# Mixture-of-experts stage: 39 sorted slots of 128 rows with whole experts resident, and 68 weight tiles turned beside the experts

## The edit

Slots are 128 rows, sorted by expert, 39 of them, each with a looked-up expert. All eight chunks of one expert's weights (16 MB) stay at fixed places in SBUF; between slots each chunk is fetched again by an indirect DMA whose index is out of bounds where the expert stays the same, so that it moves nothing; the two bias rows are fetched in the same way. The weights of experts 1 to 7 (112 DMAs instead of 64) are cast in HBM: one or two per query step through the whole of attention, 8 behind it and the last 16 behind the scatter of the routing. Expert 0 is loaded and cast straight into SBUF during routing. In the first product the rows are now the stationary operand and the weights stream 512 wide; the result is biased by VectorE, goes through gelu on ScalarE, is turned by TensorE (4 transposes a chunk) and copied by VectorE before the second product. All 68 weight tiles of layer 1 are turned beside the experts, one every 4 chunks. Buffers of attention move into the array that later holds the expert.

```diff
...
-    w1s = nc.dram_tensor("w1s", [NE * 8 * 128, 4096], BF16, kind="Internal").ap()
-    w2s = nc.dram_tensor("w2s", [NE * 8 * 128, 4096], BF16, kind="Internal").ap()
+    w1s = nc.dram_tensor("w1s", [(NE - 1) * 8 * 128, 4096], BF16, kind="Internal").ap()
+    w2s = nc.dram_tensor("w2s", [(NE - 1) * 8 * 128, 4096], BF16, kind="Internal").ap()
     xs = nc.dram_tensor("xs", [NSLOT * SLOT, D], BF16, kind="Internal").ap()
...
-        with nc.sbuf_tensor("AXA", [128, 16 * 1024], F32) as AXA:
+        with nc.sbuf_tensor("BIG", [128, 32 * 1024], F32) as BIG:
+            AXA = BIG[:, 16384:32768]
+            st["BIG"] = BIG
             st["AX"] = AXA
-            st["AXb"] = AXA[:].bitcast(BF16)
+            st["AXb"] = AXA.bitcast(BF16)
...
-NWA = 44
-NWH = 24
+NWA = 0
+NWH = 68
...
-                for i in range(2 * NSLOT):
+                for i in range(NSLOT):
...
-                    if Q >= 0:
-                        if Q < 8 * NPRE:
-                            for i in range(2 * Q, 2 * Q + 2):
-                                w_cast(K, gp, st, i)
+                    for i in casts_at(Q):
+                        w_cast(K, gp, st, i)
...
+                for i in casts_at(NQ):
+                    w_cast(K, gp, st, i)
 
...
-SLOT = 256
+SLOT = 128
 RMAX = 2048
-NSLOT = 23
-NDYN = NSLOT - NE
-NRING = 5
-NPRE = 4
-NDIR = NE - NPRE
-
-
-def slot_expert(s):
-    return NPRE + s if s < NDIR else s - NDIR
+NSLOT = 39
+SKIP = 65536.0
+CASTS = 7 * 16
+CAST_ROUTE = 16
...
-    e, q, two = i // 16, (i // 2) % 8, i % 2
-    r0 = (e * 8 + q) * 128
+    e, q, two = 1 + i // 16, (i // 2) % 8, i % 2
+    r0 = ((e - 1) * 8 + q) * 128
...
+def w_group(k):
+
+    return 4 * k + 2 if NWT - NWA > 36 else 8 * k + 9
+
+
+def casts_at(Q):
+
+    if Q < 0:
+        return range(max(0, Q + 8), max(0, Q + 9))
+    if Q < NH * 4:
+        first = 8 + Q + Q // 4
+        return range(first, first + (2 if Q % 4 == 3 else 1))
+    return range(8 + NH * 4 + NH, CASTS - CAST_ROUTE)
 
 
...
+        WB = st["BIG"][:].bitcast(BF16)
+        w1r = lambda n: WB[:, n * 8192:n * 8192 + 4096]
+        w2r = lambda n: WB[:, n * 8192 + 4096:(n + 1) * 8192]
+        BB = SB("bb", 5120, F32)
...
+        def w_direct(gp, n, two):
+            dst = (w1r, w2r)[two](n).rearrange("p (c f) -> p c f", c=(8, 4)[two])
+            gp.dma_start(out=dst, in_=w_f32(st, 0, n, two)).then_inc(S["v%d%d" % (two + 1, n)], 16)
 
...
+                step(v.tensor_tensor(v3(SE, NSLOT), OI[:, 0:7].unsqueeze(1).broadcast_to([128, NSLOT, 7]), v3(SI, NSLOT), op=ALU.is_lt))
+                step(v.reduce_sum(ES, v3(SE, NSLOT), axis=AXX))
+                step(v.tensor_tensor(ES1[:, 1:NSLOT], ES[:, 1:NSLOT], ES[:, 0:NSLOT - 1], op=ALU.subtract))
+                step(v.memset(ES1[:, 0:1], 1.0))
+                step(v.tensor_scalar(SKF, ES1, -SKIP, SKIP, op0=ALU.mult, op1=ALU.add))
+                step(v.scalar_tensor_tensor(ES1, ES, 1024.0, SKF, op0=ALU.mult, op1=ALU.add))
+                step(v.tensor_tensor(v3(WF, NSLOT), ES1.unsqueeze(2).broadcast_to([128, NSLOT, 8]), PN.unsqueeze(1).broadcast_to([128, NSLOT, 8]), op=ALU.add))
+                step(v.tensor_copy(WU, WF))
...
-                    wdirect(gp, c)
-                    if c < 2:
-                        gp.dma_start(out=whst(c), in_=wt_source(inp, WT_HH + c)).then_inc(S["whl%d" % c], 16)
-                for n in range(2, NWH):
-                    gp.wait_ge(S["wht"], n - 1)
-                    gp.dma_start(out=whst(n), in_=wt_source(inp, WT_HH + n)).then_inc(S["whl%d" % (n % 2)], 16)
+                for n in range(4):
+                    for two in range(2):
+                        w_direct(gp, n, two)
+                for i in range(4):
+                    gp.wait_ge(S["ln"], 4 * i + 4)
+                    gp.wait_ge(S["xpk%d" % i], 64)
+                    for two in range(2):
+                        w_direct(gp, 4 + i, two)
                 gp.wait_ge(S["tab"], N_POS)
-                gp.wait_ge(S["zrd"], 16 * 46)
+                gp.wait_ge(S["zrd"], 16 * NSLOT)
                 for t in range(TT):
                     for k in range(2):
                         gp.indirect_dma_start(
                             out=xs, out_offset=IOA(ap=POSU[:, 2 * t + k:2 * t + k + 1], axis=0),
                             in_=lnb(t), in_offset=None).then_inc(S["sc"], 16)
+                for i in range(CASTS - CAST_ROUTE, CASTS):
+                    w_cast(K, gp, st, i)
...
+                last_w, last_f, last_p = [gp.alloc_register("last_" + nm) for nm in ("w", "f", "p")]
+                gp.reg_mov(last_w, (NE - 1) * 1024 - 1)
+                gp.reg_mov(last_f, 2 * NE - 1)
+                gp.reg_mov(last_p, NE - 1)
+
+                def first_weights(u, n):
+                    gp.wait_ge(S["fc"], 8 * (u - 1) + n + 1)
+                    gp.indirect_dma_start(out=w1r(n), out_offset=None, in_=w1s,
+                                          in_offset=IOA(ap=wu(u, n), axis=0), bounds_check=last_w,
+                                          oob_is_err=False).then_inc(S["v1%d" % n], 16)
+
+                def second_weights(u, n):
+                    gp.wait_ge(S["pj"], 8 * (u - 1) + n + 1)
+                    gp.indirect_dma_start(out=w2r(n), out_offset=None, in_=w2s,
+                                          in_offset=IOA(ap=wu(u, n), axis=0), bounds_check=last_w,
+                                          oob_is_err=False).then_inc(S["v2%d" % n], 16)
+
...
+                for e in range(1, NE):
+                    gp.wait_ge(K.sem("WCAST%d" % e), 16 * 16)
+                for k in range(8 * (NSLOT - 1) + 5):
+                    u, n = k // 8 + 1, k % 8
+                    for t in range(NWT - NWA):
+                        if max(w_group(t) - 6, 0) == k:
+                            wh_load(t)
+                    if u < NSLOT:
+                        first_weights(u, n)
+                        if n == 5:
+                            first_bias(u, 0)
+                    if n == 1 and u >= 2:
+                        first_bias(u - 1, 1)
+                    if n == 4 and u >= 2:
+                        second_bias(u - 1)
+                    if 2 <= k < 8 * (NSLOT - 1) + 2:
+                        second_weights((k - 2) // 8 + 1, (k - 2) % 8)
 
...
-                def fc(c):
-                    s = c // 8
-                    wring(te, 1, c)
-                    if c % 8 == 0:
-                        te.wait_ge(S["xte"], 2 * (s + 1))
-                    for g in range(2):
-                        if 2 * c + g >= 2:
-                            te.wait_ge(S["ge"], 2 * c + g - 1)
-                        for jj in range(2):
-                            for dc in range(8):
-                                f0 = dc * 512 + (2 * g + jj) * 128
-                                ins = te.matmul(ps_a[:, g, jj * 256:(jj + 1) * 256], w1r(c)[:, f0:f0 + 128],
-                                                xst(s, dc), start=(dc == 0), stop=(dc == 7))
-                        ins.then_inc(S["fc"], 1)
-
-                def pj(c):
-                    s, q = c // 8, c % 8
-                    wring(te, 2, c)
-                    te.wait_ge(S["ge"], 2 * (c + 1))
-                    if q == 0 and s >= 1:
-                        te.wait_ge(S["ye"], 4 * s)
+                def whtrans(k):
+                    te.wait_ge(S["whl%d" % (k % 2)], 16 * (k // 2 + 1))
+                    te.wait_ge(S["xte"], (w_group(k) + 11) // 8)
+                    if k >= 1:
+                        te.wait_ge(S["whe"], k)
+                    for c in range(8):
+                        ins = te.transpose(ps_x[:, c, :], whst(k)[:, c * 128:(c + 1) * 128], IDN[:])
+                    ins.then_inc(S["wht"], 1)
+
+                def xtrans(u):
+                    te.wait_ge(S["xg%d" % (u % 2)], 16 * (u // 2 + 1))
+                    if u >= 1:
+                        te.wait_ge(S["xte"], u)
+                    before = len([k for k in range(NWT - NWA) if w_group(k) < 8 * u - 4])
+                    if before:
+                        te.wait_ge(S["whe"], before)
+                    for c in range(8):
+                        ins = te.transpose(ps_x[:, c, :], xg(u)[:, c * 128:(c + 1) * 128], IDN[:])
+                    ins.then_inc(S["xtp"], 1)
+
+                def first(g):
+                    u, n = g // 8, g % 8
+                    if n == 0:
+                        te.wait_ge(S["xte"], u + 1)
+                    te.wait_ge(S["v1%d" % n], 16 * (u + 1))
+                    if g >= 2:
+                        te.wait_ge(S["ad"], g - 1)
+                    for c in range(8):
+                        ins = te.matmul(ps_f[:, g % 2, :], xt(u)[:, c * 128:(c + 1) * 128],
+                                        w1r(n)[:, c * 512:(c + 1) * 512], start=(c == 0), stop=(c == 7))
+                    ins.then_inc(S["fc"], 1)
+
+                def turn(g):
+                    te.wait_ge(S["ge"], g + 1)
```

(151 more changed lines are left out.)

368 lines of the change are left out of this document (112 added, 256 removed), and 4 rows, old and new, of the table E.

## The computation

```python
x = x + L0_attn(layernorm(x))                 # 16 heads of 64, rope, full softmax
# L0_ffn: 8 experts, each row goes to its top 2
logits = xf @ router_w.T
topk_probs, topk_idx = top_k(softmax(logits), 2)
topk_probs = topk_probs / sum(topk_probs)
h   = gelu_new(einsum('nc,ech->neh', xf, w_fc) + b_fc)     # w_fc   8 x 1024 x 4096
out = einsum('neh,ehc->nec', h, w_proj) + b_proj           # w_proj 8 x 4096 x 1024
y   = einsum('nec,ne->nc', out, combine)
x = x + y
x = x + L1_attn(layernorm(x))                 # weights are used transposed: x @ Wq.T ...
x = x + L1_ffn(layernorm(x))                  # 64 slots; Wih.T, Whh.T of a GRU step
```

## Baseline

| what | value |
|---|---|
| three timed runs, us | 4157.27, 4436.29, 4422.2 (median 4422.2) |
| span of the profiled execution, us | 4162.6 (cores: 4127.6 to 4162.6) |
| busy, of the span | PE 68%, ACT 31%, DVE 29%, GpSimd 19% |
| granted clock, mean of the core | 0.821 |

### Its profile

The page is one execution under the profiler, slowest core; times in us unless marked ns, Lnnn a source line. Parts: engine busy times, 40 slices in busy tenths (PEclk is TensorE's granted clock), DMA queues, the critical chain, the costliest instruction groups (busy, mean ns, idle before and its releaser), DMA issues. The chain is left out here.

```text
span 4162.6 us, 51266 instructions; the slowest of 8 cores (4127.6 to 4162.6 us)
## 1 busy us (share of the span) xinstructions
PE 2850.9 (68%) x17566; PEld 1536.5 (37%) x17566; DVE 1190.5 (29%) x2253; ACT 1275.3 (31%) x1793; POOL 793.1 (19%) x998
## 2 busy tenths in 40 slices
PE   6864373888742154344489999999997367877763
PEld 3421131333321132222256666666664122222242
DVE  6552251666432200000000000000000675333443
ACT  1563362777302110000022222222221034655410
POOL 3432131332110310010000233323332211000000
PEclk9986686999875576766799999999998678887775
DMA  5799999906858499999899999999996632001167
GB/s 133 169 116 105 113 108 110 106 1 134 191 126 145 123 242 203 208 207 204 200 316 334 314 333 331 331 330 327 327 327 216 212 102 64 9 26 51 56 155 218
DMA packets 259678, 762.06 MB, mean 183 GB/s; under 512 B 18768, under 2 KB 105504, under 8 KB 212328
## 3 DMA queue, kind: packets, MB, share of 16 engines
q0 software_dynamic: 174592, 486.67, 55.3%
q1 hardware_dynamic: 84840, 272.11, 19.9%
HBM read 761.43 MB, written 230.16 MB: 238 GB/s over the span
## 5 line engine op out<-in xcount | busy, mean ns | idle before, releaser
L1206 PE MATMUL m_pa<-m_xst,m_ring 128*128 128x256 bf16 x5888 | 739.8, 289 | 359.5 <-DMA m_ring<-L_ffn_w_fc 328.1
L1206 PEld LDWEIGHTS m_pa<-m_xst,m_ring 128*128 128x128 bf16 x5888 | 605.9, 103 | 509.6 <-issue 381.3
L1246 ACT ACTIVATE m_mix<-m_pa,m_b1s 128x256 bf16<-128x256 f32 x736 | 308.4, 470 | 1411.6 <-PE m_pa L1206 1352.0
L573 ACT ACTIVATE AXA<-a_psc,a_sma 128x1024 bf16<-128x1024 f32 x512 | 551.0, 1114 | 404.6 <-PE a_psc L479 389.5
L1219 PE MATMUL m_py<-m_ring,m_mix 128*128 128x512 bf16 x2944 | 665.3, 379 | 0.0
L1219 PEld LDWEIGHTS m_py<-m_ring,m_mix 128*128 128x128 bf16 x2944 | 287.1, 98 | 307.9
L1682 ACT ACTIVATE b_pt<-b_psc,b_sm 128x1024 bf16<-128x1024 f32 (+1 forms) x320 | 305.8, 984 | 162.1 <-PE b_psc L1600 156.2
L492 PE MATMUL a_pcx<-AXA,a_vx 128*128 128x512 bf16 x1024 | 327.7, 403 | 0.0
L1293 DVE TENSOR_TENSOR m_mix<-m_py,m_mix 128x512 f32<-128x512 f32 x92 | 57.1, 684 | 945.7 <-PE m_py L1219 945.7
L1615 PE MATMUL b_pcx<-b_pt,b_vx 128*128 128x512 bf16 (+3 forms) x640 | 210.3, 409 | 79.4 <-DVE b_sums L1822 48.2
L1275 DVE COPY m_xst<-m_pt 128x1024 bf16<-128x1024 bf16 x46 | 29.7, 687 | 698.5 <-PE m_pt L1192 698.5
(11 more groups left out here) (370 smaller groups left out, 2750.0 us busy)
## 6 DMA issues: line engine op xcount, KB each, us to landing
w1s<-L_ffn_w_fc POOLq DMA_DIRECT2D x32, 1024.0 KB, 62.4
w2s<-L_ffn_w_proj POOLq DMA_DIRECT2D x32, 1024.0 KB, 71.9
m_ring<-L_ffn_w_fc POOLq DMA_DIRECT2D x32, 1024.0 KB
m_ring<-L_ffn_w_proj POOLq DMA_DIRECT2D x32, 1024.0 KB
w1s<-m_ring SPq DMA_DIRECT2D x32, 1024.0 KB, 11.1
w2s<-m_ring SPq DMA_DIRECT2D x32, 1024.0 KB, 11.7
m_ring<-w1s SPq DMA_DIRECT2D x32, 1024.0 KB, 23.5
m_ring<-w2s SPq DMA_DIRECT2D x32, 1024.0 KB, 21.8
```

What stands on the lines that cost most here:

```text
L573: s.activation(pt(U), ps_sc[:, U % 2, :], AF.Exp, bias=negm(p)[:, hh:hh + 1], scale=0.125).then_inc(S["ex"], 1)
L1206: ins = te.matmul(ps_a[:, g, jj * 256:(jj + 1) * 256], w1r(c)[:, f0:f0 + 128], xst(s, dc), start=(dc == 0), stop=(dc == 7))
L1246: ins = s.activation(hb(c)[:, j * 256:(j + 1) * 256], ps_a[:, g, jj * 256:(jj + 1) * 256], AF.Gelu_apprx_tanh, bias=SB1S[:, 32 * (sl % 2) ...
```

## On the chip

Change in run time: -8.7%.

The changed kernel takes 3802.98 us (median; 3782.54 to 3830.11), 0.9135 of the time before, with a 95% interval of 0.9072 to 0.9199. The profiled execution took 3830.11 us, with a span of 3828.5 us on the slowest core.

The account below looks back on a forecast made before the run. The prediction took casts to bound attention, DMA the early experts and TensorE the late ones. Casts landing at 1530, plus 1225 of chunks and 105 of expert changes, gave 2860; with layer 1's 955, 3815 us, range 3640 to 3980.

Parts of the forecast that it names:

- 112 casts at 10.5 to 11.1 us, landing near 1530 us: Before the experts: 112 casts need 1180 to 1240 us of DMA and, with start, expert 0 and routing holes, land near 1530.
- Attention ends earlier, its casts being spread out: Attention: it ends earlier with casts spread out, but the gain is swallowed by the cast queue; no size given.
- Slot 0 waits for the casts, since the first tile load stands behind that wait: Start of the experts: slot 0 still waits for the casts, near 1530 us, the first tile load standing behind that wait.
- 3.93 us a chunk, 1225 us in all: Experts: 312 chunks remain, each streaming 8192 product columns, 512 of turns and about 380 of transposes, at 3.93 us: 1225 us.
- An exchange costs 15 us, 105 us in all: Seven expert changes: 16 MB takes 50 us where a slot takes 31, priced at 15 us each after pipelining, 105 us.
- 1330: Experts' stage from 1530 to 2860 us: 1225 us of chunks plus 105 us of expert changes.
- The 955 us that layer 1 was to keep: Layer 1, after the experts end at 2860 us: unchanged at 955 us, giving the sum of 3815 us.
- Gathers out of bounds may cost like real ones: Experts, strongest rival: 39 slots take 50 us each, 1950 us, end near 4435 us; chance of slower 0.05.

## Looking back

### Why the prediction was right

The main cause of the measured 0.9135 is that all expert weights but one are already bfloat16 when the experts start, while attention pays far less for the casts than at the old rate. TensorE is busy for eight to nine tenths from 1499 us on (165 of 200 us after 1800 us). Before, the experts started at 1468 us but were held by float32 loads and stores until 2080 us, with TensorE busy 84 of 200 us. This wait of TensorE for float32 weights, between 1400 and 2080 us of the kernel before, is gone:

```profile
PE m_pa L1206 <- DMA m_ring<-L_ffn_w_fc: 328.1, 27, 19.7
```

It takes two parts together. Casting seven experts on the old kernel at the old rate of two per query step changed nothing (ratio 0.999): attention's last exponential moved from 1112 to 1450 us. Leaving out the tile turns alone gave about 2 per cent, and the new timetable of the casts alone about 2 per cent. The new timetable with the tile turns left out gave 0.938 (0.926 to 0.950), on the old 256-row slots, and started the experts at 1525 us.

The step from 0.938 to 0.9135 comes with the small slots. Part of it is that the 0.938 kernel stored 68 tiles of zeros beside its experts at a DMA share of 0.99, which held TensorE to 172 of 200 us; its experts took 1447 us. At equal rows (46 slots of 128) the new form of the experts took 1529 us on core 5 and 1649 us on the slowest core, against 1374 to 1393 us in the old form with seven experts cast, so chunk for chunk it is the slower one (ratio of the kernel 0.976). The seven fewer slots, which slots of 128 rows allow, give that back and a little more: the changed kernel's experts took 1379 us on the slowest core and 1311 to 1332 us on six of the eight, with all tiles turned in them. What the form gives is room: with whole experts resident the DMA share falls from 0.99 to 0.27 between exchanges, and the 68 tiles are turned there at about 0.9 us for two (a slot of 30.8 us with tiles, 29.9 without).

Point by point, with the profiled execution at 3828 us and 3815 us predicted:

- "112 casts at 10.5 to 11.1 us, landing near 1530 us": right within 37 us. They landed at 1493 us, and the experts started at 1499.
- "Attention ends earlier, its casts being spread out": right, 941 instead of 1112 us. It was not seen that this needs the tile turns gone: with the same timetable on the old slots, and the tile turns in place, it ended at 1188 us.
- "Slot 0 waits for the casts, since the first tile load stands behind that wait": slot 0 did wait, but another wait came first. The barrier held all engines: GpSimd sat in it for 157.5 us, from its last cast issue at 1332.6 us. With the last 16 casts issued behind the barrier, and the tiles turned eight chunks later, TensorE started at 1351 us. No gain was seen in the time (ratio 0.9151, interval 0.9079 to 0.9224), since TensorE then stood 142.8 us behind slot 0 until the casts had landed, some 14 us later than before when counted from the end of routing. The Trainium skill, DMA: Bandwidth & Descriptors, section "SWDGE vs HWDGE vs iDMA", says that a cast during a DMA is possible only from GpSimd. That fits here: every cast, tile load and gather shares this one issuer.
- "3.93 us a chunk, 1225 us in all": right away from exchanges, where most slots took 30.8 to 32 us, 3.85 to 4.0 us a chunk. On cores 2 and 3 a few took 34 to 36 us.
- "An exchange costs 15 us, 105 us in all": too small on the cores that set the time. On core 3 the two slots of an exchange took about 41 us each instead of 31, so 21 us an exchange and 148 us in all; TensorE's waits there add to 143.5 us. Counted in the same way, over slots of 30.8 us, it was 158 us on core 2, 127 us on cores 6 and 7, and 101 to 112 us, near the estimate, on the other four. Why two cores pay more at like clocks is open. Left out of the sum were the 2.6 MB of biases and their place in the queue: the first half of the new bias, which chunk 0 needs, is issued behind nine gathers of 1.05 MB. With no bias moved the stage was 60 us shorter on core 3 and 32 to 54 us on the others.
- The experts' stage was 1381 us on the slowest core and not 1330, the start 31 us earlier and layer 1 7 us shorter than predicted. That the sum came within 13 us is in part luck: these errors nearly cancelled. On six cores the stage was 1311 to 1332 us, as forecast. The 955 us that layer 1 was to keep are 9 us under its 964 us in the trace of the kernel before; it took 948.
- "Gathers out of bounds may cost like real ones": they don't. With every slot fetching, the kernel took 5054.31 us, 61 to 69 us a late slot instead of 31. But they complete in queue order, as the empty bias gathers showed.

### What to carry to other kernels

Work put beside another stage is hidden only if its rate stays under that stage's and nothing that the stage needs queues behind it on the same issuer; here the same 112 casts on the old kernel let attention's last exponential come at 1450 us at two per query step, and at 1188 us spread over all of it. They are never free: with no cast beside it ScalarE was busy for 151 us of 200, with the spread casts for 131. Two moves that gave 2 per cent each by themselves gave 6 together, so look in the trace for what holds the first one back. When data is exchanged in place, issue what is needed first ahead of the bulk; this order was not tried here. And read more than the slowest core: a cost taken from it alone, here 21 us an exchange, may be 15 on the others.

### What was not expected of the hardware

- A gather whose indices are all out of bounds moves nothing but holds its place. VectorE waited 117 us in all for 13 gathers of that kind, with weights issued ahead of them.
- GpSimd waited 147 to 159 us, by core, at the barrier when it had issued 16 casts of about 10 us just ahead of it, and 6 to 15 us where they were issued after it (8.0 us in the kernel before, which has none there). The code up to that barrier has no wait that names these casts.
- In the kernel with 46 slots late slots took 30 to 41 us on core 1 and 29.9 us on core 5, at a granted clock of 0.98 and 1.00 between 2800 and 3000 us. That is more than the clock explains. In the changed kernel the experts took 1379 us on core 3 and 1311 us on core 5, at mean clocks of 0.836 and 0.839. Both stay open.
